# Per-head q and k weights as 64x64 blocks, q steps on four quadrants of TensorE's array, Wv requested last

## What was changed

Wq and Wk are sent as 64 columns a chunk (head 2c on partitions 0 to 63, head 2c+1 on 64 to 127), half the bytes of before. VectorE zeroes `wk_b` and copies k's blocks onto the diagonals (two copies of 64 partitions for one of 128); TensorE's first instruction waits for the second. q's blocks are used as they are: a q step becomes four 64x64 matmuls of 512 columns, each with its own quarter of the array. In odd chunks the two heads change places in `PS_K` and so in `qf_b`; `kv_t` follows with twice as many matmuls of half the columns, and the z columns are spread by four copies a sequence in place of two. Wv's load goes behind aux_weight2's.

```diff
     def load_first():
         e.dma_start(out=eye_f[:], in_=eye_d).then_inc(s_w["eye"], 16)
-        e.dma_start(out=xb_b[0][:], in_=wk_d).then_inc(s_xb[0], 16)
+        e.dma_start(out=xb_b[0][:, 0:D // 2], in_=wk_d).then_inc(s_xb[0], 16)
...
     load("wq", wq_b[:], wq_d)
+    big("a2", a2_b, a2_d)
     load("wv", wv_b[:], wv_d)
-    big("a2", a2_b, a2_d)
...
     for c in range(NCH):
-        i = mm(chunk(ps_kv[seq], c), chunk(wv_b, c), chunk(gt_b, c), True, True)
+        for k in range(2):
+            to, fro = c * 128 + 64 * k, c * 128 + 64 * (k ^ c % 2)
+            i = mm(ps_kv[seq][:, to:to + 64], chunk(wv_b, c),
+                   gt_b[:, fro:fro + 64], True, True)
...
         c = 2 * p + c2
-        r = mm(chunk(PS_K, c2, 512), chunk(wq_b, c),
-               xnt[:, c * SEQLEN + b * 512:c * SEQLEN + (b + 1) * 512], True, True)
+        for k in range(2):
+            row, col = 64 * k, 64 * (k ^ c2)
+            lo = c * SEQLEN + b * 512
+            r = mm(PS_K[col:col + 64, c2 * 512:(c2 + 1) * 512],
+                   wq_b[row:row + 64, c * 64:(c + 1) * 64],
+                   xnt[row:row + 64, lo:lo + 512], True, True)
...
-    e.wait_ge(v_w, 2)
+    e.wait_ge(v_w, 3)
...
+        e.tensor_copy(
+            bass.AP(zblk_b, 64 * k * 256 + k, [[256, 64], [64, 4]]),
+            bass.AP(PS_G, 64 * (k * 1024 + k), [[1024, 64], [256, 4]]))
         i = e.tensor_copy(
-            bass.AP(zblk_b, 64 * k * 256 + k, [[256, 64], [64, 4], [34, 2]]),
-            bass.AP(PS_G, 64 * (k * 1024 + k), [[1024, 64], [256, 4], [128, 2]]))
+            bass.AP(zblk_b, 64 * (1 - k) * 256 + 35 - k, [[256, 64], [64, 4]]),
+            bass.AP(PS_G, 64 * (k * 1024 + k) + 128, [[1024, 64], [256, 4]]))
...
+    e.memset(wk_b[:], 0.0).then_inc(v_const, 1)
...
     wait_xb(e, 0)
-    e.tensor_copy(wk_b[:], xb_b[0][:]).then_inc(v_w, 1)
-    e.wait_ge(v_const, 4)
+    e.wait_ge(v_const, 5)
+    for k in range(2):
+        e.tensor_copy(bass.AP(wk_b, 64 * k * 1025, [[1024, 64], [128, NCH], [1, 64]]),
+                      xb_b[0][64 * k:64 * (k + 1), 0:D // 2].rearrange(
+                          "p (c n) -> p c n", c=NCH)).then_inc(v_w, 1)
```

More of the change, by code:

```diff
@@ L98, in build_nc @@
     x_d = nc.dram_tensor("x", [ROWS, D], F32, kind="ExternalInput").ap()
-    wq_d = nc.dram_tensor("wq", [128, D], F32, kind="ExternalInput").ap()
-    wk_d = nc.dram_tensor("wk", [128, D], F32, kind="ExternalInput").ap()
+    wq_d = nc.dram_tensor("wq", [128, D // 2], F32, kind="ExternalInput").ap()
+    wk_d = nc.dram_tensor("wk", [128, D // 2], F32, kind="ExternalInput").ap()
     wv_d = nc.dram_tensor("wv", [128, D], F32, kind="ExternalInput").ap()
@@ L111, in build_nc @@
     A = nc.alloc_sbuf_tensor
-    wq_b = A("wq_b", [128, D], BF16)
+    wq_b = A("wq_b", [128, D // 2], BF16)
     wk_b = A("wk_b", [128, D], BF16)
@@ L1192 @@
     Wv = np.asarray(L0_attn_Wv, dtype=f32)
-    wq = np.zeros((128, NCH, 128), dtype=f32)
-    wk = np.zeros((128, NCH, 128), dtype=f32)
+    wq = np.zeros((128, NCH, 64), dtype=f32)
+    wk = np.zeros((128, NCH, 64), dtype=f32)
     wv = np.zeros((128, NCH, 128), dtype=f32)
@@ L1199 @@
             s = slice(64 * k, 64 * k + 64)
-            wq[s, c, s] = Wq[2 * c + k]
-            wk[s, c, s] = Wk[2 * c + k]
+            wq[s, c] = Wq[2 * c + k]
+            wk[s, c] = Wk[2 * c + k]
             wv[s, c, s] = Wv[2 * c + k]
     common = {
-        "wq": wq.reshape(128, D),
-        "wk": wk.reshape(128, D),
+        "wq": wq.reshape(128, D // 2),
+        "wk": wk.reshape(128, D // 2),
         "wv": wv.reshape(128, D),
```

## The computation

```python
def attn(x):                                   # x: layer-normed rows, 16 heads of 64
    q, k, v = (einsum('bhsd,hde->bhse', x, W) for W in (Wq, Wk, Wv))   # W: 16 x 64 x 64
    qf, kf = elu(q) + 1, elu(k) + 1
    kv = einsum('bhsd,bhse->bhde', kf, v);  z = sum(kf, over s)
    ctx = einsum('bhsd,bhde->bhse', qf, kv) / (einsum('bhsd,bhd->bhs', qf, z) + 1e-6)
    return ctx @ Wo                            # Wo: 1024 x 1024
def ffn(x):
    return tanh(((x @ weight) @ aux_weight1) @ aux_weight2 + bias)
x = x + layernorm(attn(layernorm(x)))          # x: 16 x 2048 x 1024 float32
x = x + layernorm(ffn(layernorm(x)))
```

## Where the time went without the edit

| what | value |
|---|---|
| time, median of 3 runs (lowest to highest) | 476.93 us (476.82 to 476.96) |
| the profiled execution: its time, its span on the slowest core | 475.6 us, 473.9 us |
| spans of the 8 cores | 471.2 to 473.9 us |
| busy: PE, ACT, POOL, DVE | 82%, 74%, 64%, 61% |
| chain that ended last, by engine | PE 40%, issue 17%, ACT 14%, POOL 12%, DVE 8%, DMA 7% |
| of it: PE into PS_H, PS_A, PS_K, PS_G | 14%, 13%, 5%, 4% |
| of it: DMA first<-x, DMA xb_b<-wk, ACT exq_b | 5%, 2%, 2% |
| PE MATMUL PS_K<-xnt,wq_b 128*128 128x512 (q steps) | x61, mean 379 ns of one |
| PE MATMUL PS_G<-gt_b,wv_b 128*128 128x128 (`kv_t`) | x8 for one sequence, x8 for the other |
| DMA wk (SyncE's queue), wq and wv (GpSimd's queue) to landing | 9.6 us, 46.4 us, 49.6 us |

### Profiler output for the unedited kernel

One profiled execution on the slowest core, in us unless ns is written; L12 is line 12 of the kernel. 1 busy time (PEld: TensorE's weight loads), 2 busy tenths in 40 slices (PEclk: granted clock), 3 DMA queues, 4 the chain that ended last, 5 costly groups with the idle time before them and its releaser, 6 DMA issues.

```text
span 473.9 us, 9633 instructions; the slowest of 8 cores (471.2 to 473.9 us)
## 1 busy us (share of the span) xinstructions
PE 389.1 (82%) x2716; PEld 198.1 (42%) x2764; DVE 290.8 (61%) x351; ACT 351.0 (74%) x494; POOL 304.9 (64%) x455
## 2 busy tenths in 40 slices
PE   0444488988788877999789899988999999999983
PEld 0333344444344444544444344443444444444431
DVE  2345547899788966558787585786555555353323
ACT  1567647998678755688779969886899997777762
POOL 5667858887526455358887756575577676666652
PEclk9999999999999997999999989999999999999987
DMA  7999998455261236523832722462462563752213
GB/s 173 264 244 256 245 262 246 151 175 177 84 158 70 76 107 166 192 93 112 246 122 105 172 100 110 137 197 96 144 212 95 153 207 130 188 209 103 89 44 133
DMA packets 29875, 73.95 MB, mean 156 GB/s; under 512 B 4480, under 2 KB 12800, under 8 KB 29824
## 3 DMA queue, kind: packets, MB, share of 16 engines
q1 hardware_dynamic: 22848, 51.85, 34.7%
q10 hardware_dynamic: 4608, 16.78, 10.3%
q0 software_dynamic: 2368, 4.72, 7.0%
HBM read 60.88 MB, written 16.91 MB: 164 GB/s over the span
## 4 chain that ended last, share of the span: by engine, by line
PE 40%; issue 17%; ACT 14%; POOL 12%; DVE 8%; DMA 7%; ACTq 1%; POOLq 1%; DVEq 0%; SPq 0%
PE PS_H L563 14%; PE PS_A L563 13%; PE PS_K L563 5%; DMA first<-x 5%; PE PS_G L563 4%; DVE big_aq L924 2%; ACT exq_b L1059 2%; DMA xb_b<-wk 2%; POOL mb_s L515 2%; ACT junk_b L1117 2%; POOL big_aq L520 2%; ACT big_aq L1100 2%; ACT junk_b L1108 2%; POOL ve_s L437 2%; POOL r_s L513 1%
## 5 line engine op out<-in xcount | busy, mean ns | idle before, releaser
L563 PE MATMUL PS_H<-big_wt,xn2t_b 128*128 128x512 bf16 x426 | 101.1, 384 | 4.0 <-ACT den_s L1092 2.8
L563 PE MATMUL PS_A<-big_a,qf_b 128*128 128x512 bf16 x244 | 59.1, 390 | 6.6 <-DVE big_aq L924 5.5
L563 PEld LDWEIGHTS PS_H<-big_wt,xn2t_b 128*128 128x128 bf16 x432 | 41.1, 99 | 51.4 <-issue 8.3
L1126 ACT ACTIVATE junk_b<-big_aq,nm_s 128x1024 bf16<-128x1024 f32 x32 | 36.9, 1153 | 27.8 <-DVE big_aq L924 27.5
L931 DVE SCALAR_TENSOR_TENSOR big_aq<-big_aq,r_s 128x1024 f32<-128x1024 f32 x31 | 40.4, 1302 | 24.4 <-POOL big_aq L491 24.4
L924 DVE SCALAR_TENSOR_TENSOR big_aq<-PS_A,r_s,xb_b 128x1024 f32<-128x1024 f32 x24 | 30.8, 1283 | 34.6 <-POOL r_s L508 34.6
L855 DVE SCALAR_TENSOR_TENSOR kf_b<-ex_b,kf_b 128x1024 bf16<-128x1024 bf16 x32 | 43.0, 1344 | 11.0 <-ACT ex_b L1049 10.5
L870 DVE SCALAR_TENSOR_TENSOR qf_b<-exq_b,qf_b 128x1024 bf16<-128x1024 bf16 x32 | 46.2, 1443 | 4.8 <-ACT exq_b L1059 4.8
L491 POOL TENSOR_SCALAR big_aq<-big_aq,mb_s 128x1024 f32<-128x1024 f32 x31 | 41.5, 1340 | 9.5 <-POOL mb_s L486 9.5
L513 POOL TENSOR_TENSOR r_s<-ss_s,pw_s 128x1 f32<-128x1 f32 x32 | 26.0, 814 | 33.3 <-ACT junk_b L1126 33.3
L439 POOL TENSOR_TENSOR r_s<-ve_s,pw_s 128x1 f32<-128x1 f32 x64 | 40.7, 636 | 9.8 <-POOL ve_s L437 0.5
(11 more groups left out here) (122 smaller groups left out, 810.3 us busy)
## 6 DMA issues: line engine op xcount, KB each, us to landing
first<-x ACTq DMA_DIRECT2D x32, 512.0 KB, 5.6
xb_b<-x SPq DMA_DIRECT2D x32, 512.0 KB, 3.5
y<-big_aq SPq DMA_DIRECT2D x31, 512.0 KB, 3.0
rdbc_b<-rden_scratch SPq DMA_DIRECT2D x16, 512.0 KB, 6.9
xb_b<-wt SPq DMA_DIRECT2D x8, 512.0 KB, 12.3
xb_b<-wo SPq DMA_DIRECT2D x8, 512.0 KB, 7.6
big_a<-a POOLq DMA_DIRECT2D x1, 2048.0 KB, 43.2
big_aq<-a POOLq DMA_DIRECT2D x1, 2048.0 KB, 76.2
```

Source lines behind the costliest of these rows:

```text
L563: return e.matmul(out, lhsT, rhs, start=start, stop=stop, skip_group_check=True)
L1126: e.activation(junk(), x1_b[g % 5], AF.Square, bias=nm3_s[:, g:g + 1], scale=RSQ_D, accum_out=ss_s[j][:, 1:2]).then_inc(a_s3, 1)
```

## A guess before measuring

The prediction took DMA traffic in the first 80 us and TensorE in the q-step slots as bounds: 1.3 + 2.3 - 0.5 = 3.1 us less, 473.8 us, range 470.5 to 477.2 us.

## Measured

New time over old: 0.9955, so close to no change.

The changed kernel takes 475.83 us (median of 11 executions). Measured side by side with the kernel before, the ratio is 0.9955 with a 95% interval of 0.9938 to 0.9971: 2.1 us less of 476.93 us, between 1.4 and 3.0 us. (Ratios leave out executions in which one die ran at a lower clock.)

The account below looks back on a forecast made before the run.

Parts of the forecast that it names:

- 1.3 us at the start: First 80 us: 0.52 MB fewer bytes make 2.0 us at 258 GB/s; 1.3 us counted, as GpSimd's work holds part.
- 2.3 us by the q steps: Slots with q steps: each 0.09 us shorter, about 26 of 32 on TensorE's chain, 2.3 us less.
- 0.5 us of additions: Two more z copies a sequence and kv_t with 16 matmuls for 8: 0.5 us more for both sequences.
- TensorE starts 0.7 to 0.9 us earlier: Kernel start: TensorE waits for Wk's cast, ending at 11.92 us; half the bytes start it 0.7 to 0.9 us earlier.
- A q step falls from 0.43 to 0.34 us: q step on TensorE: four quadrants take one 0.215 us pass plus 0.12 us switching, 0.09 us less than two full matmuls.
- 26 of the 32 q steps: q-step slots: about 26 of 32 steps stand where TensorE is on the chain, so their shortening counts.
- The rival, that the row halves cannot write one bank together: q steps: row halves sharing a bank do not run side by side, 0.55 us a step, 479.2 us total; chance 0.13.

## Review

### Why the prediction was right in its sum, and wrong in its larger term

The measured gain, 2.1 us (1.4 to 3.0), lies in the forecast range, and its direction was forecast; 3.1 us had been expected: 1.3 us at the start, 2.3 us by the q steps, less 0.5 us of additions. That the time fell into the range owes much to luck. The range, 470.5 to 477.2 us, was wide enough to hold the time of the kernel before, and the larger of the two gains did not come.

**The main cause of the outcome is the start, by the smaller Wq and Wk.** With the q steps, `kv_t` and z copies of the kernel before, the smaller weights alone (with Wv's load moved) gave a ratio of 0.9971 (0.9954 to 0.9988), 1.4 us less, at the same granted clock (0.984 in both). Moving Wv's load alone gave 1.0006 (0.9992 to 1.0020), nothing. The quadrants with their additions, on the weights of before, gave 1.0016 (0.9995 to 1.0037), nothing.

Within the start, the likely path is the bytes of Wk ahead of the first rows of `weight` on SyncE's queue. 1.05 MB more directly behind Wk cost 7.0 us (1.0146), because the first row of `weight`, which ScalarE sums before it goes on to the next tile, was centred 9.4 us later; the same bytes on GpSimd's queue behind Wq cost nothing (0.9968). Halving Wk takes 0.26 MB off the first queue, and by proportion to 7.0 us for 1.05 MB that is an estimate of 1.7 us. The row itself came 0.8 us earlier (1.3 us with the smaller weights alone), less than the 2.4 us that the same proportion gives. That Wk and not Wq is the half that pays follows from these runs by exclusion; Wk's blocks alone were not run.

The Trainium skill, "DMA: Bandwidth & Descriptors", Queues, rings and completion order, says that each DMA engine goes round between the queue rows it has work for, packet by packet, and that it consumes the descriptors of one ring in order. By that rule an added load holds up what stands behind it in its own queue most. This case's runs agree, with 7.0 us and nothing for the same 1.05 MB, though the second load was also moved later, 50.6 us after it was asked for.

Step by step:

- *TensorE starts 0.7 to 0.9 us earlier, since it waited for Wk's cast.* Right: its first matmul moved from 11.76 to 11.05 us, and to 10.81 us with the smaller weights alone, as medians over the cores.
- *1.3 us for the whole start, by 0.52 MB at 258 GB/s.* The size was about right, 1.4 us (0.6 to 2.2) with the smaller weights alone. The reason was too broad: with the DMA engines full, 1.05 MB cost 7.0 us at one place and nothing at another. What counts is what the bytes stand in front of.
- *A q step falls from 0.43 to 0.34 us.* Its own part was forecast exactly, 0.34 us, but the term left out half of the price. It took the cost of the denominators' four-abreast matmuls from their start to the next start, 0.12 us over two passes, and so saw only the time behind such a group. Nearly as much again stands ahead of it: 0.09 us between the last full matmul's place and the first quadrant. One pass, 0.216 us, and both prices, 0.22 us, make 0.43 to 0.44 us, which is what two full passes cost. From the start of one group of full matmuls (`attend`) to that of the next (`ffn_half`) it is 3.88 us before and after. The quadrants alone gave 1.0016 (0.9995 to 1.0037), where the prediction's terms for them made 1.8 us less. This is the step that failed. The trace of the kernel before already had the missing part, one line above the group that was read (core 0; full matmuls otherwise start 0.216 us apart, here it is 0.31 us):

```profile
288.64 0.38 PE L563 MATMUL PS_A<-big_a,qf_b 128*128 128x512 bf16 x1
288.95 0.40 PE L563 MATMUL PS_H<-qf_b,zblk_b 128*32 128x512 bf16 x4
```

- *26 of the 32 q steps stand where TensorE sets the time.* Wrong too: that TensorE is on the chain, or busy (98% from 340 to 388 us), does not make it the limit. With each quadrant matmul issued twice, 0.22 us more in each of 32 steps, the ratio was 0.9961 (0.9944 to 0.9977), that of the changed kernel, and the distances between fixed instructions grew by 0.8 us in all, where 26 steps would have made 5.6 us. Two reasons can be seen. From 91 to 116 us GpSimd's own program of a slot takes 6.06 us, as is shown below; it is the slots' period before, after and with the doubled matmuls. Later, `attend` waits for ScalarE's copy of the tile two before it, which ends at 350.07 us where `attend` starts at 350.21 us; ScalarE's part of the loop does not depend on the length of a q step until TensorE's own work fills the 0.12 us that it idles there. With 0.22 us added, the slot grew by 0.10 us, which is what is left of it over the 0.12 us.
- *The additions cost 0.5 us.* Too much: they lengthen the work of VectorE by 0.22 us (z copies) and of TensorE by 0.12 us (`kv_t`) in a sequence, but in the first the slot with the z copies grew by 0.27 us (9.01 to 9.28 us), of which 0.09 us came back, and in the second it took 9.28 us before and 9.29 us after, on the one core each whose clock did not fall there.
- *The rival, that the row halves cannot write one bank together* and a step takes two passes, did not happen: all four quadrants start within 0.010 us and the next group 0.333 us after the last of them.

The chain of the changed kernel from 92 to 100 us (start us, us, what), which is GpSimd from end to end, shows the slot's period:

```profile
93.04 1.00 POOL wo_b L472
...
94.23 0.20 POOL ve_s L437
...
96.28 1.19 POOL xn_b L458
...
97.56 1.04 POOL nm_s L461
...
99.11 1.00 POOL wo_b L472
```

From one centred weight row to the next it is 6.07 us, with nothing but GpSimd's own instructions between. And the loop of the attention slots, ScalarE in the kernel before:

```profile
346.12 1.11 ACT L1117 ACTIVATE junk_b<-PS_A,epsr_s 128x1024 bf16<-128x1024 f32 x1 [0.39 <-PE PS_A L563]
...
347.23 1.01 ACT L1056 ACTIVATE qf_b<-PS_K 128x1024 bf16<-128x1024 f32 x1
348.13 1.02 ACT L1059 ACTIVATE exq_b<-PS_K 128x1024 bf16<-128x1024 f32 x1
349.04 1.03 ACT L1068 ACTIVATE xn2t_b<-PS_G 128x1024 bf16<-128x1024 bf16 x1
```

`attend` ends, ScalarE squares its result, empties PS_K twice and then copies the turned tile, and the next `attend` starts 0.14 us after that. PS_K was complete well before ScalarE came to it at 347.23 us, since the q step started at 345.75 us; whether that is 0.18 us sooner or 0.2 us later is of no account.

What stays open: the changed kernel (2.1 us less) did better than the sum of its two halves (1.4 us less and 0.8 us more), and the steady distances give it no gain behind the start. The three intervals, each 0.8 to 1.0 us to either side, just allow it. The changed kernel and its halves were also timed on different occasions: the kernel before had a median of 477.9 us beside the changed kernel and of 476.2 us beside the halves, a difference of 1.7 us that has nothing to do with the change. So the size of the gain is less certain than its interval says, and 1.4 us for the smaller weights, measured against 32 executions of the kernel before, is the firmer number.

### What to carry to other kernels

Before packing matmuls into quarters of the array, count what stands around the group: here 0.09 us ahead and 0.13 us behind, together as much as one full pass of 512 columns, so one pass saved is nothing gained. A second packed pass behind the first cost 0.22 us and no new price, so several in a row should pay; no run here shows such a gain. To know whether a step limits a kernel, make it longer: 7 us of added q matmuls cost 0.8 us, and that says more than a busy share of 98%. For an effect of 1 us, compare distances between two instructions of the same core, which agreed within 0.06 us where medians of starts moved by 0.7 us and more by chance. In a start that fills the DMA engines, shorten what stands in front of the first thing that an engine waits for.

### What the runs showed of the hardware

Four 64x64 matmuls of 512 columns run together. Each of two PSUM banks is written by two of them, one from either half of the array's rows, at different partitions: starts 0.003 us apart, 0.400 us each, one pass of 0.216 us for four. The Trainium skill, "TensorEngine Tiling (Array Packing)", Restrictions and Gotchas, says that different row tiles cannot access the same PSUM bank at once; here, with different partitions of the bank, the measurement decides, and they can. The Trainium skill, the same page, Tiling Modes (Key Properties), says that a change of the tiling mode drains TensorE; the 0.09 and 0.13 us around the group agree with that.

The granted clock has short stretches at its lower level, 1.2 of 2.4 GHz: from 272.0 to 275.3 us core 0 of the kernel before was granted 0.51 and core 5 1.00, though TensorE had been busy for 2.02 of the 4 us before that on either. This one came on 7 of 8 cores before and after, on 5 with the smaller weights alone, on 2 with 1.05 MB more on GpSimd's queue, and on none with the doubled quadrant matmuls. From the residual of tile 10 to that of tile 11 core 5 of the kernel before, which had none, took 9.3 us and core 0, which had one, 11.0 us. So 1 to 2 us come and go with it, about the size of the whole effect. It is part of why the kernels with the doubled matmuls and with more on GpSimd's queue look as fast as they do: their mean granted clock over the timed executions was 0.988 and 0.987, that of the kernel before 0.984, so it is not the luck of one execution. Why the stretch stayed away there was not found out. The kernel with more on GpSimd's queue is also 0.5 us shorter from the residual of tile 11 to that of tile 22 (97.18 us) on every core, and this stays unexplained.
